# A three-unit order for state-space layers, one product per decay argument, and mixtures routed in two batches

### What does this kernel compute?

```python
# one state-space layer, four in a row: h = h + layer(rmsnorm(h))
z, xBC, dt = jnp.split(h @ Wi, [D_INNER, D_INNER + CONV_DIM], axis=-1)
xBC = silu(cb + sum(xp[:, k:k + L, :] * cw[:, k] for k in range(4)))   # causal, 4 taps
xs, Bm, Cm = jnp.split(xBC, [D_INNER, D_INNER + D_STATE], axis=-1)     # 8 heads of 32, state 128
dt = softplus(dt + dtb); dA = exp(dt * -exp(Alog)); dtx = dt[..., None] * xs
# per token: hs = hs * dA + dtx (x) B ;  y = hs . C
y = rmsnorm((ys + Dh * xs) * silu(z), gw) @ Wo
# mixture: top 2 of 16 experts by softmax, and a shared expert
acc = acc + ((silu(x @ g) * (x @ u)) @ d) * c[:, None]                 # for each expert
```

### What does the change do?

Three units are now in work at once: a step n ends unit n, convolves and turns n+1, projects and sums decays for n+2, and normalises n+3. All loops are unrolled; every turn of a PSUM bank is claimed in a table. The decay argument of four heads is one product: the selection matrix (`cdiag`) carries, beside the constant part, rows of the decays themselves, which eight small DMAs put there for each unit; exp is then cut at 1 by a minimum in VectorE's product, and GpSimd sets the upper part of `C.B` to zero. There are four exponential buffers instead of two. The sums of squares go from VectorE to ScalarE, softplus has a shorter polynomial, and weights are scaled once by GpSimd instead of in every layer. The mixtures normalise and route in two batches of 1024 tokens, take the shared expert first, and spread the coefficients by DMA from SBUF to SBUF instead of by products; each unit's output is stored when it is ready.

```diff
-    eb = [sb(f"eb{i}", [P, 4, CHUNK]) for i in range(2)]
+    eb = [sb(f"eb{i}", [P, 4, CHUNK]) for i in range(EBUFS)]
...
+        def diagonal(m):
+            p = m % 2
+            sp.wait_ge(pm_r, TURN_M["cT", m] + 1)
+            if m < 2:
+                sp.wait_ge(s_sel[p], 16 * UC)
+            else:
+                for q in range(2):
+                    sp.wait_ge(pd_w[q], 4 * (m - 1))
+            for h in range(HEADS):
+                sp.dma_start(cdiag[p][ONE + h:ONE + PARTS * HEADS:HEADS, :, h, :],
+                             cTs[p][h:PARTS * HEADS:HEADS, :].rearrange("k (c t) -> k c t", c=UC)
+                             ).then_inc(s_diag[p], 16)
...
+        def causal(m):
+            if not there(m):
+                return
+            g.wait_ge(pg_r, TURN_G["G", m] + 1)
+            nc.gpsimd.affine_select(out=Gs[m % 2][:], in_=Gs[m % 2][:], compare_op=ALU.is_ge, fill=0.0, base=0,
+                                    pattern=[[0, UC], [1, CHUNK]], channel_multiplier=-1).then_inc(s_Gm, 1)
...
+        for n in range(FIRST, STEPS + 1):
+            root2(n - 1)
+            root(n + 3)
+            decayed(n + 1)
+            causal(n + 1)
+            taps(n + 2)
+            finish(n - 1)
+            gate(n)
...
+        def decay(D):
+            n, i = divmod(D, 8)
+            if not there(n):
+                return
             c, q = i // 2, i % 2
             cs = slice(c * P, (c + 1) * P)
             if i == 0:
-                at(pe, pm_r, 3, n, 3)
-            at(pe, pd_r[q], 5 - q, n, pd_turn(i) + FREE)
-            bk = PDk[q]
-            pe.matmul(bk[:], identb[:], maskneg[:].rearrange("p h t -> p (h t)"), start=True, stop=False)
-            for r in range(4):
-                pe.matmul(bk[:, r * P:(r + 1) * P], selh[:, 4 * q + r, :], cTs[p][:, cs],
-                          start=False, stop=False, skip_group_check=True)
-            ins = pe.matmul(bk[:], cTs[p][:, cs], negsel[:, 4 * q:4 * q + 4, :].rearrange("k h t -> k (h t)"),
-                            start=False, stop=True)
-            ins.then_inc(pd_w[q], 1)
...
+        pe.wait_ge(s_par, 1)
+        for n in range(FIRST, STEPS + 1):
+            decay(8 * n + 4)
+            decay(8 * n + 5)
+            S(n)
+            hT(n + 2)
+            y(8 * n + 0)
+            Einter(n)
+            dt(n + 2)
+            decay(8 * n + 6)
+            xproj(n + 1, 2)
+            zproj(n + 1, 0)
+            y(8 * n + 1)
+            y(8 * n + 2)
+            inter(n)
+            decay(8 * n + 7)
+            y(8 * n + 3)
+            sumsq(n - 1)
+            zproj(n + 1, 1)
+            outp(n - 1)
+            xturn(n + 1, 0)
+            cum(n + 2)
+            decay(8 * n + 8)
+            xturn(n + 1, 1)
+            y(8 * n + 4)
+            y(8 * n + 5)
+            decay(8 * n + 9)
+            xproj(n + 2, 3)
+            bturn(n + 1)
+            G(n + 1)
+            cTr(n + 2)
+            decay(8 * n + 10)
+            y(8 * n + 6)
+            y(8 * n + 7)
+            decay(8 * n + 11)
+            xproj(n + 2, 0)
+            xproj(n + 2, 1)
...
+        def squares(m):
+            if not there(m):
+                return
+            act.wait_ge(s_h, m + 1)
+            need(act, s_ss, m)
+            if m >= 2:
+                act.wait_ge(s_rs, m - 1)
+            hs = rows_of(m).start
+            for c in range(UC):
+                ins = nc.scalar.activation(sqa[:, c, :], h_tok[:, hs + c, :], ACT.Square, scale=DM ** -0.5,
+                                           accum_out=ss[m % 2][:, c:c + 1])
+            ins.then_inc(s_ss, 1)
...
+            tap(n + 1, 1)
+            Scopy(n)
+            hnT_copy(n + 2)
+            E(8 * n + 4)
+            expv(n + 2)
+            tap(n + 1, 2)
+            Eint(n)
+            E(8 * n + 5)
+            square(n - 1)
+            E(8 * n + 6)
+            silu(n + 1, 3)
+            zsilu(n + 1, 0)
+            silu(n + 1, 0)
+            zsilu(n + 1, 1)
+            silu(n + 1, 1)
+            silu(n + 1, 2)
+            E(8 * n + 7)
+            squares(n + 3)
+            split_a(n + 2)
+            E(8 * n + 8)
+            E(8 * n + 9)
+            tap(n + 2, 3)
+            Btok_copy(n + 1)
+            Gs_copy(n + 1)
+            tap(n + 2, 0)
+            E(8 * n + 10)
+            E(8 * n + 11)
...
+        def M(D):
+            n, i = divmod(D, 8)
+            if not there(n):
+                return
             if i == 0:
-                at(v, pg_r, 4, n, 1)
-            at(v, pd_r[q], 5 - q, n, pd_turn(i) + 1 + FREE)
-            V.tensor_tensor(eb[q][:], eb[q][:], Gs[p][:, c, None, :].to_broadcast([P, 4, CHUNK]),
-                            ALU.mult).then_inc(s_M, 1)
+                v.wait_ge(s_Gm, n + 1)
+            v.wait_ge(pd_r[D % 2], D // 2 + 1)
+            e = eb[D % EBUFS]
+            V.scalar_tensor_tensor(e[:], e[:], 1.0, Gs[n % 2][:, i // 2, None, :].to_broadcast([P, 4, CHUNK]),
+                                   ALU.min, ALU.mult).then_inc(s_M, 1)
...
+            cT_copy(n + 1)
+            taps(n + 1, 0)
+            M(8 * n + 0)
+            taps(n + 1, 1)
+            M(8 * n + 1)
+            dt_bias_add(n + 2)
+            M(8 * n + 2)
+            M(8 * n + 3)
+            taps(n + 1, 2)
+            finish_b(n - 2)
+            yinter(n)
+            M(8 * n + 4)
+            softplus(n + 2)
+            start_next(n + 3)
+            meansq(n - 1)
+            M(8 * n + 5)
+            residual(n - 1)
+            dtx_(n + 1, 0)
+            M(8 * n + 6)
+            dtx_(n + 1, 1)
+            split_b(n + 2)
+            M(8 * n + 7)
+            normal(n + 3)
+            finish_a(n - 1)
+            gate(n)
...
+        def spread(u):
+            sp.wait_ge(s_cT, u + 1)
+            if u >= 2:
+                sp.wait_ge(s_mix, (u - 1) * G)
+            for j in range(R):
+                src = cT[mo.per * j:mo.per * (j + 1), u, None, :].to_broadcast([mo.per, mo.f, UNIT])
+                sp.dma_start(cb[u % 2][:, j, :], src).then_inc(s_cb[u % 2][2 * j // R], 16)
...
+        for k in range(WARM):
+            pe.matmul(PAcc[k % 2][:, 0:P], shared.ident[:], shared.ident[:], start=True, stop=True)
+        turned(0)
+        turned(1)
+        logits(0)
+        logits(1)
+        gate_up(0)
+        gate_up(1)
+        for k in range(UNITS * G):
+            if k == 0:
+                coefficients(0)
+            elif k in (1, 2):
+                turned(k + 1)
+            if k >= 1:
+                down(k - 1)
+                gate_up(k + 1)
+            if k == 1:
+                coefficients(1)
+            elif k in (3, 4):
+                logits(k - 1)
+            elif k in (8, 9):
+                coefficients(k - 6)
+            i = k - (UNITS - 1) * G
+            if i >= 0 and pr is not None:
+                if i == 0:
+                    pe.wait_ge(pm_r, len(TURN_M))
+                pr.start_tensor(pe, PM, i)
+        down(UNITS * G - 1)
...
+        def mix(k):
+            u, g, b, t = k // G, ORDER[k % G], k % 2, it[k % BUFS]
+            v.wait_ge(up_w, k + 1)
+            v.wait_ge(gate_r, k + 1)
+            need(v, s_down, k - BUFS + 1)
+            V.tensor_tensor(t[:], sg[b][:], PUp[b][:], ALU.mult).then_inc(up_r, 1)
+            v.wait_ge(up_r, k + 1)
+            if g == R:
+                v.sem_inc(s_mix, 1)
+            else:
+                v.wait_ge(s_cb[u % 2][2 * g // R], 16 * R // 2 * (u // 2 + 1))
+                V.tensor_tensor(t[:], t[:], cb[u % 2][:, g, :], ALU.mult).then_inc(s_mix, 1)
```

More of the change, by code:

```diff
@@ L26 @@
 EPS = 1e-5
-GTAPS = (3,)
-VTAPS = tuple(g for g in range(4) if g not in GTAPS)
+GROUPS = (3, 0, 1, 2)
+STEPS = LAYERS * UNITS
+EBUFS = 4
+ONE, PAIRS = 32, 64
+LOG1P = (0.08333302, 0.01250673, 0.00218764, 0.00054711)
 PROWS = LAYERS * (4 + 2 + 1) + 1
 PCW, PCB, PGW, PBN, PD_, PDTB, PA_, PLEN = 0, 16, 20, 22, 23, 25, 33, 41
-FREE = 1
 def program(nc, x, W_in, conv_w, conv_b, dt_bias, A_log, D, gate_norm_w, W_out, block_norm_w, final_norm_w,
@@ L58, in program @@
         with ExitStack() as ctx:
-            mixture(nc, ctx, bank, shared, shared.moe1, "f1", False)
-        with ExitStack() as ctx:
-            store(nc, ctx, shared, out)
+            mixture(nc, ctx, bank, shared, shared.moe1, "f1", out=out)
 def allocators(nc, ctx):
@@ L145, in mamba @@
     cT = [sb(f"cT{i}", [P, BATCH]) for i in range(2)]
[L146 to L151, removed]
+    wmods = sb("wmods", [P, 2 * 6 * P])
+    wmod = [wmods[:, i * 6 * P:(i + 1) * 6 * P].rearrange("p (j d) -> p j d", j=6) for i in range(2)]
     h_tok = sb("h_tok", [P, CHUNKS, DM])
@@ L168, in mamba @@
     va = [sb(f"va{i}", [P, UC * HEADS]) for i in range(8)]
-    dts = sb("dts", [P, UC, HEADS])
+    dts = [sb(f"dts{p}", [P, UC, HEADS]) for p in range(2)]
     av = sb("av", [P, UC * HEADS])
@@ L303, in _ @@
         last.then_inc(s_const, 1)
-        for t, v in ((ones, 1.0), (triu, 1.0), (cp, 0.0)):
```

(267 more changed lines are left out.)

1066 lines of the change are left out of this document (473 added, 593 removed).

### What does the profiler show before the change?

How to read it: one execution, slowest core, us unless ns; L and a number is a source line. 1 busy time by engine, 2 the same in 40 slices (tenths; PEclk the granted TensorE clock), 3 DMA queues, 4 the chain that set the end, 5 groups by cost and what they waited for, 6 DMA issues and landing times. The chain is left out here.

```text
span 1010.9 us, 17671 instructions
## 1 busy us (share of the span) xinstructions
PE 795.7 (79%) x6019; PEld 511.1 (51%) x6093; DVE 689.5 (68%) x1779; ACT 462.3 (46%) x783; POOL 260.3 (26%) x234
## 2 busy tenths in 40 slices
PE   2577888777877788877897537999978989886697
PEld 2463555445554455544654334555544555555454
DVE  2768978777788877888787666555455665744554
ACT  2256465654666645665566111222325655552221
POOL 1323534432244223432334260000430202001000
PEclk7688999989999899899998757999969999996799
DMA  5500000000000000000000000000000000000001
GB/s 164 119 2 1 1 2 1 2 1 2 1 2 1 1 3 2 1 1 1 2 1 2 1 0 1 0 0 0 1 1 2 2 1 3 1 2 1 0 1 41
DMA packets 21773, 9.30 MB, mean 9 GB/s; under 512 B 13197, under 2 KB 20906, under 8 KB 21690
## 3 DMA queue, kind: packets, MB, share of 16 engines
q1 hardware_dynamic: 19178, 7.41, 2.9%
q10 hardware_dynamic: 2512, 0.79, 0.3%
HBM read 7.15 MB, written 1.05 MB: 8 GB/s over the span
## 5 line engine op out<-in xcount | busy, mean ns | idle before, releaser
L1064 DVE TENSOR_TENSOR eb<-eb,Gs 128x512 f32<-128x512 f32 x128 | 92.6, 725 | 44.7 <-ACT eb L827 23.1
L1922 DVE TENSOR_REDUCE mx<-bank 128x2 f32<-128x512 f32 x128 | 83.8, 687 | 56.6 <-PE bank L1782 56.6
L505 PE MATMUL bank<-hnT,wi 128*128 128x512 f32 x192 | 107.5, 659 | 10.4 <-DVE cv L1036 9.1
L1036 DVE SCALAR_TENSOR_TENSOR cv<-bank,pla,cv 128x510 f32<-128x510 f32 x144 | 107.0, 744 | 3.4
L611 PE MATMUL bank<-eb,dtx 128*32 128x128 f32 x1024 | 56.9, 296 | 60.6 <-DVE eb L1064 60.4
L827 ACT ACTIVATE eb<-bank 128x512 f32<-128x512 f32 x128 | 74.8, 599 | 57.3 <-PE bank L599 48.6
L1782 PE MATMUL bank<-km,q 32*128 32x256 f32 x512 | 77.6, 419 | 21.0 <-ACT Pt L1875 14.0
L1875 ACT ACTIVATE Pt<-bank 128x512 f32<-128x512 f32 x128 | 69.5, 595 | 52.8 <-PE bank L1796 52.7
L1408 ACT ACTIVATE f_sg<-bank 128x512 f32<-128x512 f32 x56 | 33.3, 598 | 130.0 <-PE bank L1330 129.9
L1483 DVE TENSOR_TENSOR f_it<-f_sg,bank 128x512 f32<-128x512 f32 x56 | 38.5, 687 | 74.1 <-PE bank L1330 59.6
L611 PEld LDWEIGHTS bank<-eb,dtx 128*32 128x32 f32 x1024 | 20.6, 110 | 133.3 <-DVE eb L1064 101.7
(11 more groups left out here) (241 smaller groups left out, 1684.2 us busy)
## 6 DMA issues: line engine op xcount, KB each, us to landing
wi_all<-in_W_in SPq DMA_DIRECT2D x1, 1164.0 KB, 10.8
x_tok<-in_x SPq DMA_DIRECT2D x4, 256.0 KB, 14.1
out_x<-x_tok SPq DMA_DIRECT2D x1, 1024.0 KB, 4.5
wo_all<-in_W_out SPq DMA_DIRECT2D x1, 512.0 KB, 9.2
moe_gate<-in_gate SPq DMA_DIRECT2D x1, 512.0 KB
moe_up<-in_up SPq DMA_DIRECT2D x1, 512.0 KB
moe_down<-in_down SPq DMA_DIRECT2D x1, 512.0 KB
wi_all<-in_W_in SPq DMA_DIRECT2D x1, 388.0 KB, 5.6
```

The costliest lines, as they stand in the source:

```text
L505: pe.matmul(bk[:], wi[:, off:off + P], hnT[:], start=True, stop=True).then_inc(w, 1)
L1036: ins = V.scalar_tensor_tensor(acc[:, :, s:], src[:, :, :SEQ - s], pla[:, j:j + 1], acc[:, :, s:], ALU.mult, ALU.add)
L1064: V.tensor_tensor(eb[q][:], eb[q][:], Gs[p][:, c, None, :].to_broadcast([P, 4, CHUNK]), ALU.mult).then_inc(s_M, 1)
L1922: V.tensor_reduce(mx[s][:, :, col], PN[H % NB][:].rearrange("p (c t) -> p c t", c=2), AX.X, ALU.max).then_inc(n_r[H % NB], 1)
```

### How long did it take before?

| what | value |
|---|---|
| time, median of 3 runs | 1012.93 us (1010.77 to 1021.53) |
| the profiled execution's time, span | 1012.57 us, 1010.9 us |
| busy of the span | PE 79%, DVE 68%, ACT 46%, POOL 26% |
| gate products of the 16 steps (L389), first and last start | 97.6 us, 567.6 us |
| second mixture on the chain that ended last: start, first gated product | 917.1 us, 945.8 us |
| on that chain: 16 chunks of router logits (L1355), one coefficient product (L1335) | 6.65 us, 0.22 us |
| output, from issue to landing | 4.5 us |
| granted PE clock, 300 to 400 us, 560 to 600 us | 0.95, 0.63 |

### What did the forecast say?

No engine was taken as full in the state-space layers; waits on neighbours in a fixed order of work stretched a unit to 31.3 us. Sum: 1013 - 102 + 10 - 31 = 890 us, range 845 to 945.

### What happened to the run time?

Slower: a run takes 12.4% more time than it did.

The kernel takes 1140.8 us instead of 1014.4: slower, ratio 1.124 (95% interval 1.117 to 1.130). The forecast was 890 us. The profiled execution's span is 1138.4 us.

The account below looks back on a forecast made before the run.

Parts of the forecast that it names:

- I take 24.5 us for a unit: State-space layers: a unit falls from 31.3 us to 24.5 us, with some waiting left.
- VectorE's busy time: State-space layers: VectorE loses about 4.3 us of its 24.4 us a unit, so 20 remain.
- well below: State-space layers: TensorE, at 24.8 us of a unit before, falls well below VectorE (20 us) and ScalarE (near 20).
- the 7.5 and more: State-space layers: 32 narrow decay products leave about 7.5 us of TensorE's busy time, the mask products more.
- GpSimd's loop: State-space layers: GpSimd's loop through gate, roots and residual, with taps, estimated at 22 to 23 us.
- 102 us saved, less about 10: State-space layers: 6.8 us saved in each of 15 units, less about 10 us for a deeper pipeline filling more slowly.
- I take 31 us in all: Mixtures and store: 31 us saved in all, after setting the first spreading of coefficients against the gains.
- Against this stands the first spreading of coefficients: Mixtures: the first spreading of coefficients counts against the gains; no size of its own was given.
- the gains listed for the mixtures: Mixtures: coefficient products 10 us, earlier routing about 7 in each, store 4; less blocking between units may give more.
- The strongest way to the other side: State-space layers: GpSimd's loop and decay-row transfers arrive late, unit 34 us, kernel 1043 us; slower by over 1% had chance 0.04.

### Why was the prediction wrong?

The kernel took 1140.8 us where 890 were forecast, with a range of 845 to 945. The cause is one term: the spreading of the mixtures' coefficients by DMA from SBUF. A unit of 512 tokens has sixteen coefficient rows of 2 KB; each is read 64 times in the first mixture and 32 times in the second, and the rows that a transfer reads lie in neighbouring partitions, 2 or 4 of them. Where the engines read the same neighbours, the rate was 27 to 33 GB/s whatever the number of DMA engines. A 2 KB packet took 148 ns at the median with two engines (first mixture, 520 to 560 us) and 302 ns with four (start of the second, 1020 to 1045 us), which is 28 and 27 GB/s; with all sixteen (one transfer per expert) it was 33 GB/s, at a share of the DMA engines of 86.5% instead of 11.9%, and the kernel took 1119.2 us. Later in a unit of the second mixture the four engines reached up to 78 GB/s (mean 60, 1045 to 1065 us); why was not tested. A unit of the first mixture needs 2 MB, so 75 us at 28 GB/s, while its products take about 24. VectorE waited 255.9 us for coefficients, 203.1 of them in the first mixture, and TensorE for VectorE. With the rows read from DRAM instead the kernel takes 890.0 us, with the reads going to 64 different partitions of SBUF (which leaves out the coefficients themselves, with the same work) 889.6 us: 251 us of the measured 1140.8 are this.

The Trainium skill, "SBUF — State Buffer", section "Door 1: The DMA port swizzle", states that partitions 0 to 3 share one DMA port and 4 to 7 another, and gives 27.2 GB/s for a port. The traces agree: 28 GB/s with neighbours, 50 GB/s on two engines as soon as the two source partitions lie 4 apart (kernel 959.9 us), and about 200 from 64 partitions. The Trainium skill, "DMA: Bandwidth & Descriptors", section "Why a DMA increments its semaphore by 16 and not by 1", says that a transfer runs on the largest number of engines up to 16 that divides the slowest dimension of both sides. The trace agrees, with 11.9% of 16 engines for a slowest dimension of 2, and with 86.5% for 64. By that rule alone the spreading would have been mended by one transfer per expert, and the 1119.2 us say that it wasn't.

Point by point:

- "I take 24.5 us for a unit" of the state-space layers: 24.0 us measured, but its parts came out otherwise. VectorE's busy time was to fall to 20 us of a unit; it is 312.75 / 340 x 24.0 = 22.1 us, mostly since the product with the exponentials takes 0.93 us on average instead of 0.72 (8 of them, 1.7 us a unit). TensorE was to fall "well below" VectorE and ScalarE; it is at 288.89 / 340 x 24.0 = 20.4 us and ScalarE at 18.5, so TensorE fell by 4.4 us a unit and not by the 7.5 and more that was forecast for the products taken out; why is open. What sets the pace was not tested, GpSimd's loop (put at 22 to 23 us) or another; VectorE at 92% is nearer to being full than any other engine.
- "102 us saved, less about 10" for a pipeline that fills more slowly: the first gate product starts 10.0 us later, and the layers end 99.4 us earlier in the traces. With the old mixtures put back the kernel takes 913.8 us, 98 less than before. The forecast for the layers was 92.
- "I take 31 us in all" for the mixtures: most of the gain was there, but the spreading hid it. With the rows read from DRAM the kernel is 24 us faster than with the old mixtures (890.0 against 913.8 us). The coefficient products left out, the routing of one half before the first expert and the store in pieces are in these 24 us together; they weren't told apart. That the kernel with this repair takes just the 890 us of the forecast is in part luck: the layers saved 98 us and not 92, the mixtures 24 and not 31.
- "Against this stands the first spreading of coefficients": this is the step that failed. The sum took the spreading as something paid once per mixture, gave it no number (the gains listed for the mixtures are 10, twice 7 and 4 us, 28 in all, and 31 were taken), and let the rest be hidden. It was a stream of 48 transfers of 256 KB, 12 MB, on top of what the kernel moved, and its rate was not worked out. The stages with the mixtures lost 227 us (184.6 and 42.4) instead of gaining 31.
- "The strongest way to the other side" (GpSimd's loop and the small transfers of decay rows arrive late, a unit takes 34 us, the kernel 1043) did not happen: the unit took 24.0 us, and no wait for these transfers shows at the product that reads them, which waited 37.3 us for ScalarE's exponentials. The large transfers of coefficients were not on the list of dangers.

The clock went with the waits: in the slow first mixture TensorE was busy 39% of the time and the mean granted clock was 0.69, with the rows read from DRAM 88% and 0.95. So a part of the 251 us is a slower TensorE; it was not told apart.

### What carries over to other kernels?

A transfer that spreads a row over partitions moves the size of its target, and here its rate was set by where it read: work out bytes per unit against the unit's time before calling it hidden. When a broadcast from SBUF is slow, look at the share of the DMA engines and at GB/s together. Here few engines busy (11.9%, 28 GB/s) meant a short slowest dimension, and that was only the first of two limits: all engines busy at nearly the same rate (86.5%, 33 GB/s) meant that they queued at the source. Copying the rows to DRAM first removed it (890.0 us); source partitions 4 apart, on two and four engines, removed most of it (959.9 us).

### What did the runs show of the hardware that was not expected?

- One row of SBUF at a time, read over and over by sixteen engines, gave 33 GB/s, with median packets of 1.07 us for 2 KB; the same packets from DRAM took 84 ns at the median, and so did packets from two SBUF partitions 4 apart on two engines (85 ns).
- VectorE's product with the exponentials took 685 ns at the median but up to 2.85 us, in the kernel after. The long ones near 304 and 307 us lie beside GpSimd's adding and gating (timeline of VectorE, then of GpSimd: start, us, instruction):

```profile
303.52 1.32 DVE L1191 SCALAR_TENSOR_TENSOR eb<-eb,Gs 128x512 f32<-128x512 f32 x1
...
306.99 1.97 DVE L1191 SCALAR_TENSOR_TENSOR eb<-eb,Gs 128x512 f32<-128x512 f32 x1
```

```profile
304.26 1.72 POOL L464 TENSOR_TENSOR yt<-yt,yi 128x512 f32<-128x512 f32 x1
306.06 2.35 POOL L469 TENSOR_TENSOR yt<-yt,sz 128x1024 f32<-128x1024 f32 x1
```

  GpSimd's addition is longer too, 1.72 us instead of 1.27 in the kernel before. Three convolution products of VectorE (L1161), which also read PSUM, lie between the two and kept to 2.30 us together, near their usual 0.745 each. That the two engines hinder one another there is likely, but no run tested it.
